# A three-layer feature-interaction tower over 512 samples: 17 parts, first and last of 16 samples, instead of 16 parts of 32

### What does this kernel compute?

```python
e = jnp.stack([tbl_0[ids[:, 0]], ..., tbl_31[ids[:, 31]]], axis=1)   # (512, 32, 16) float32
xk = x0 = e
outs = []
for W in (W0, W1, W2):                       # (32, 32, 64), (32, 64, 64), (32, 64, 64)
    xk = jax.nn.relu(jnp.einsum('bmd,bhd,mhk->bkd', x0, xk, W))
    outs.append(jnp.sum(xk, axis=2))
z = jnp.concatenate(outs, axis=1)            # (512, 192)
h = jnp.concatenate([z, dense_ctx], axis=1)  # (512, 208)
h = jnp.maximum(h @ W_top1 + b_top1, 0.0)    # (512, 512)
h = jnp.maximum(h @ W_top2 + b_top2, 0.0)    # (512, 256)
y = h @ W_top3                               # (512, 1)
```

### What was edited?

The parts become 17: the first and the last have 16 samples, 15 between them have 32. A short part has 256 columns, so that its operations are half as long. Layer 2 of part 0 comes ahead of layer 1 of part 1, and all products of part 0 are on VectorE. The gathers, the groups given to GpSimd and the slots' former readers are listed anew, and the small layers run five times, over 112, 128, 128, 96 and 48 samples.

```diff
-PARTS, C, S = 16, 4, 8
-PW = C * S * D
...
+C = 4
+SIZES = [4] + 15 * [8] + [4]
+PARTS = len(SIZES)
...
-PLAIN, LATE = (4, 8), (12, 13, 14)
+PLAIN, LATE = (2, 6, 10), (13, 14, 15)
 
 GATHER_AHEAD = 3
-GATHERS = [10, 7, 7, 7, 7, 10, 7, 7, 7, 10, 7, 7, 7, 4, 0, 0, 0]
-MLP_PARTS = 4
+GATHERS = [5, 7, 7, 10, 7, 7, 7, 10, 7, 7, 7, 10, 7, 7, 3, 0, 0, 0]
+
+HIDS = N1 // P + N2 // P + 1
+CHUNKS = [(0, 3), (4, 7), (8, 11), (12, 14), (15, 16)]
...
             yield 1, it
         if it + 1 < PARTS:
             yield 0, it + 1
-        if it > 0:
+        if it == 0:
+            yield 2, 0
+        if it > 1:
             yield 2, it - 1
...
 def on_pool(layer, part, g):
     if layer == 1:
-        return g == 3
+        return g == 3 and part > 0
     if layer == 2:
-        return (g == 3 and part not in PLAIN) or (g == 2 and part in LATE)
+        return (g == 3 and part > 0 and part not in PLAIN) or (g == 2 and part in LATE)
     return False
...
+def former_readers(part, g):
+
+    was = part - WIDE_SLOTS
+    return [(2, was, n) for n in range(4) if was >= 0
+            and n * width(was) < (g + 1) * width(part) and g * width(part) < (n + 1) * width(was)]
+
+
+def mlp_after(layer, part):
+
+    for chunk, (first, last) in enumerate(CHUNKS[:-1]):
+        if (layer, part) == (1, last + 2):
+            return 1, chunk
+        if (layer, part) == ((0, last + 3) if last + 3 < PARTS else (2, last + 1)):
+            return 2, chunk
+        if (layer, part) == ((2, last + 1) if last + 3 < PARTS else (2, last + 2)):
+            return 3, chunk
+    return None
...
-            gather(0, GATHER_AHEAD * S)
+            gather(0, BEGIN[GATHER_AHEAD])
...
-                            mm = nc.tensor.matmul(ps_y[K * c:K * c + K, bank, 0:HALF], weights,
-                                                  moving[:, c * HALF:(c + 1) * HALF],
+                            mm = nc.tensor.matmul(ps_y[K * c:K * c + K, bank, 0:half], weights,
+                                                  moving[:, c * half:(c + 1) * half],
```

More of the change, by code:

```diff
@@ L15, with width, samples @@
 N1, N2 = 512, 256
-PARTS, C, S = 16, 4, 8
-PW = C * S * D
-HALF = PW // 2
-RUN = S * D
-SAMPLES = C * S
+C = 4
+SIZES = [4] + 15 * [8] + [4]
+PARTS = len(SIZES)
+BEGIN = [sum(SIZES[:n]) for n in range(PARTS + 1)]
+PW = C * max(SIZES) * D
+def width(part):
+    return C * SIZES[part] * D
+def samples(first, last):
+    return slice(C * BEGIN[first], C * BEGIN[last + 1])
 TILES0 = 5
@@ L53, with part_of @@
 PRODUCTS = [(layer, part, g) for layer, part in STAGES for g in range(len(GROUPS[layer]))]
+def part_of(column):
+    return next(part for part in range(PARTS) if column < BEGIN[part + 1])
 def on_pool(layer, part, g):
     if layer == 1:
-        return g == 3
+        return g == 3 and part > 0
     if layer == 2:
-        return (g == 3 and part not in PLAIN) or (g == 2 and part in LATE)
+        return (g == 3 and part > 0 and part not in PLAIN) or (g == 2 and part in LATE)
     return False
@@ L87, in pool_done @@
     return sum(STAGES.index(x[:2]) <= upto for x in POOL_PRODUCTS)
+def former_readers(part, g):
[11 more added lines that the diff above has]
+    return None
 def build(nc, ins, out):
-    rows = nc.dram_tensor("x0_rows", (PARTS, 2 * F, PW), F32, kind="Internal").ap()
+    rows = nc.dram_tensor("x0_rows", (PARTS, 2 * F * PW), F32, kind="Internal").ap()
     with ExitStack() as ctx:
@@ L106, in build @@
         base = [sb(f"base{s}", [P, PW]) for s in range(2)]
-        wide = [sb(f"wide{s}", [P, TILES, PW]) for s in range(WIDE_SLOTS)]
+        wide = [sb(f"wide{s}", [P, TILES * PW]) for s in range(WIDE_SLOTS)]
         z = sb("z", [P, ZSLOTS, 4, PW])
@@ L162, in build, with tiles, by_tile @@
         block = ctx.enter_context(nc.Block())
-        def flat(t, a, b):
-            return t[:, a:b, :].rearrange("p t c -> p (t c)")
+        def tiles(part, a, b):
+            return wide[part % WIDE_SLOTS][:, a * width(part):b * width(part)]
+        def by_tile(run, part):
+            return run.rearrange("p (t c) -> p t c", c=width(part))
         @block.sync
@@ L171, in park @@
             def park(part):
[L172 to L175, removed]
+                sp.wait_ge(rows_in[part], 16 * SIZES[part])
+                run = SIZES[part] * D
+                sp.dma_start(bass.AP(rows.tensor, part * 2 * F * PW, [[run, P], [F * width(part), 2], [1, run]]),
+                             x0[:, BEGIN[part] * D:BEGIN[part + 1] * D].unsqueeze(1).broadcast_to([P, 2, run])
+                             ).then_inc(rows_parked[part], 16)
             def load_base(part):
@@ L181, in load_base @@
                     sp.wait_ge(x0_ready, part - 1)
-                sp.dma_start(base[part % 2][:],
-                             bass.AP(rows.tensor, part * 2 * F * PW, [[PW, F], [0, 4], [1, PW]])
+                pw = width(part)
+                sp.dma_start(base[part % 2][:, 0:pw],
+                             bass.AP(rows.tensor, part * 2 * F * PW, [[pw, F], [0, 4], [1, pw]])
                              ).then_inc(base_in[part % 2], 16)
             def load_wide(part):
+                pw = width(part)
                 for g in range(4):
-                    if part >= WIDE_SLOTS:
-                        former = (2, part - WIDE_SLOTS, g)
+                    for former in former_readers(part, g):
                         if on_pool(*former):
@@ L193, in load_wide @@
                             sp.wait_ge(z_vector, DVE_PRODUCTS.index(former) + 1)
-                    sp.dma_start(flat(wide[part % WIDE_SLOTS], 4 * g, 4 * g + 4),
-                                 bass.AP(rows.tensor, (part * 2 * F + 4 * g) * PW, [[PW, F], [4 * PW, 4], [1, 4 * PW]])
+                    sp.dma_start(tiles(part, 4 * g, 4 * g + 4),
+                                 bass.AP(rows.tensor, part * 2 * F * PW + 4 * g * pw,
+                                         [[pw, F], [4 * pw, 4], [1, 4 * pw]])
                                  ).then_inc(wide_in[part % WIDE_SLOTS][g], 16)
@@ L204, in _ @@
                     load_base(part + 1)
-            sp.wait_ge(hid_ready, (N1 // P + N2 // P + 1) * (PARTS // MLP_PARTS))
+            sp.wait_ge(hid_ready, HIDS * len(CHUNKS))
             sp.dma_start(out.rearrange("b one -> one b"), y_row[0:1, :]).then_inc(out_done, 16)
@@ L220, in gather @@
                         x0[:, n * D:(n + 1) * D], None, ins["tables"],
-                        bass.IndirectOffsetOnAxis(ap=idx[:, n:n + 1], axis=0)).then_inc(rows_in[n // S], 16)
+                        bass.IndirectOffsetOnAxis(ap=idx[:, n:n + 1], axis=0)).then_inc(rows_in[part_of(n)], 16)
             def multiply(layer, part, g):
@@ L233, in multiply @@
                     one = x2_copy[part % 2]
-                nc.gpsimd.tensor_tensor(z_own[:, n % OWN_SLOTS], one[:].unsqueeze(1).broadcast_to([P, 4, PW]),
-                                        wide[part % WIDE_SLOTS][:, 4 * g:4 * g + 4, :], ALU.mult).then_inc(z_pool, 1)
-            gather(0, GATHER_AHEAD * S)
+                pw = width(part)
+                nc.gpsimd.tensor_tensor(z_own[:, n % OWN_SLOTS, :, 0:pw],
+                                        one[:, 0:pw].unsqueeze(1).broadcast_to([P, 4, pw]),
+                                        by_tile(tiles(part, 4 * g, 4 * g + 4), part), ALU.mult).then_inc(z_pool, 1)
+            gather(0, BEGIN[GATHER_AHEAD])
             for it in range(PARTS + 1):
-                first = GATHER_AHEAD * S + sum(GATHERS[:it])
+                first = BEGIN[GATHER_AHEAD] + sum(GATHERS[:it])
                 for product in POOL_PRODUCTS:
@@ L242, in _ @@
                         multiply(*product)
-                gather(first, first + GATHERS[it] // 2)
+                gather(first, first + (GATHERS[it] + 1) // 2)
                 for product in POOL_PRODUCTS:
@@ L246, in _ @@
                         multiply(*product)
-                gather(first + GATHERS[it] // 2, first + GATHERS[it])
+                gather(first + (GATHERS[it] + 1) // 2, first + GATHERS[it])
         @block.vector
@@ L256, in reduce01 @@
                 dve.wait_ge(both_ready, 4 * (part + 1))
-                nc.vector.tensor_reduce(pooled01[:, part * SAMPLES:(part + 1) * SAMPLES],
-                                        both[part % 2][:].rearrange("p (s d) -> p s d", d=D),
+                nc.vector.tensor_reduce(pooled01[:, samples(part, part)],
+                                        both[part % 2][:, 0:width(part)].rearrange("p (s d) -> p s d", d=D),
                                         AX_X, ALU.add).then_inc(reduced01, 1)
@@ L262, in reduce2 @@
                 dve.wait_ge(x3_ready, 2 * (part + 1))
-                nc.vector.tensor_reduce(pooled2[0:K, part * SAMPLES:(part + 1) * SAMPLES],
-                                        x3[0:K].rearrange("p (s d) -> p s d", d=D),
+                nc.vector.tensor_reduce(pooled2[0:K, samples(part, part)],
```

(90 more changed lines are left out.)

### What does the profiler show before the change?

How to read it: one execution, slowest core, us unless ns; L and a number is a source line. 1 busy time by engine, 2 the same in 40 slices (tenths; PEclk the granted TensorE clock), 3 DMA queues, 4 the chain that set the end, 5 groups by cost and what they waited for, 6 DMA issues and landing times. The chain is left out here.

```text
span 345.1 us, 6193 instructions
## 1 busy us (share of the span) xinstructions
PE 290.9 (84%) x2512; PEld 185.2 (54%) x2512; DVE 276.7 (80%) x160; ACT 149.6 (43%) x397; POOL 273.1 (79%) x166
## 2 busy tenths in 40 slices
PE   0004848999999999999999999999999999979985
PEld 0002525655555556666565666665656567556654
DVE  0014919999999999799999999799999985498830
ACT  1003172737273636437272729154545455280412
POOL 4777878899899897895989887977989995958930
PEclk9999696999999999999999999999999999999999
DMA  7486979596958394939476767649394920840000
GB/s 210 96 298 247 378 230 385 205 398 217 344 200 328 112 383 129 402 111 331 180 273 256 281 256 279 265 152 372 99 378 152 391 79 19 322 198 1 2 0 2
DMA packets 21807, 77.30 MB, mean 224 GB/s; under 512 B 4145, under 2 KB 11185, under 8 KB 13458
## 3 DMA queue, kind: packets, MB, share of 16 engines
q1 hardware_dynamic: 16018, 73.47, 55.8%
q0 software_dynamic: 4096, 1.06, 2.8%
q10 hardware_dynamic: 1664, 2.36, 2.4%
HBM read 74.78 MB, written 2.10 MB: 223 GB/s over the span
## 5 line engine op out<-in xcount | busy, mean ns | idle before, releaser
L290 DVE TENSOR_TENSOR z<-ps_x,wide 128x2048 f32<-128x2048 f32 x111 | 248.3, 2282 | 41.2 <-DMA wide<-x_rows 24.0
L444 PE MATMUL ps_y<-z,w 128*64 128x256 f32 x1776 | 211.7, 390 | 46.4 <-DVE z L290 46.1
L444 PEld LDWEIGHTS ps_y<-z,w 128*64 128x64 f32 x1776 | 128.1, 140 | 122.1 <-issue 49.8
L234 POOL TENSOR_TENSOR z_own<-x_copy,wide 128x2048 f32<-128x2048 f32 x33 | 150.5, 4566 | 19.1 <-PE ps_y L444 10.2
L219 POOL DMA_INDIRECT x<-in_tables_dram,idx x128 | 122.0, 953 | 35.3 <-issue 34.3
L322 ACT ACTIVATE ps_x<-ps_y 64x256 f32<-64x256 f32 x128 | 45.7, 357 | 117.0 <-PE ps_y L444 114.3
L444 PE MATMUL ps_y<-z_own,w 128*64 128x256 f32 x528 | 62.1, 379 | 0.0
L322 ACT ACTIVATE x_copy<-ps_y 64x256 f32<-64x256 f32 x128 | 48.5, 379 | 3.2
L444 PEld LDWEIGHTS ps_y<-z_own,w 128*64 128x64 f32 x528 | 38.1, 137 | 18.9
L322 ACT ACTIVATE x<-ps_y 64x256 f32<-64x256 f32 x32 | 12.2, 380 | 44.6 <-PE ps_y L444 44.2
L322 ACT ACTIVATE both<-ps_y 64x256 f32<-64x256 f32 x64 | 24.2, 379 | 1.6
(11 more groups left out here) (12 smaller groups left out, 18.1 us busy)
## 6 DMA issues: line engine op xcount, KB each, us to landing
wide<-x_rows SPq DMA_DIRECT2D x64, 1024.0 KB, 8.8
base<-x_rows SPq DMA_DIRECT2D x16, 256.0 KB, 2.9
x<-in_tables_dram,idx POOLq DMA_INDIRECT x128, 4.5
x_rows<-x SPq DMA_DIRECT2D x16, 128.0 KB, 1.8
w<-in_w_dram ACTq DMA_DIRECT2D x1, 1024.0 KB, 7.7
top<-in_W_top_dram ACTq DMA_DIRECT2D x1, 512.0 KB, 8.0
top1a<-in_W_top_dram ACTq DMA_DIRECT2D x1, 256.0 KB, 7.0
w<-in_w_pairs_dram ACTq DMA_DIRECT2D x1, 160.0 KB, 2.6
```

The costliest lines, as they stand in the source:

```text
L234: nc.gpsimd.tensor_tensor(z_own[:, n % OWN_SLOTS], one[:].unsqueeze(1).broadcast_to([P, 4, PW]), wide[part % WIDE_SLOTS][:, 4 * g:4 * g + ...
L290: nc.vector.tensor_tensor(z[:, n % ZSLOTS], one.unsqueeze(1).broadcast_to([P, 4, PW]), wide[part % WIDE_SLOTS][:, a:b, :], ALU.mult).then_ ...
L444: mm = nc.tensor.matmul(ps_y[K * c:K * c + K, bank, 0:HALF], weights, moving[:, c * HALF:(c + 1) * HALF], start=t == 0, stop=t == total - 1)
```

### How fast was the old version?

| quantity | before |
|---|---|
| median of 3 runs | 346.78 us (345.57 to 347.65) |
| the profiled execution | 346.86 us, span 345.1 us |
| PE busy | 290.9 us (84%), 2512 matmul passes |
| VectorE busy (DVE) | 276.7 us (80%) |
| GpSimd busy (POOL) | 273.1 us (79%) |
| ScalarE busy (ACT) | 149.6 us (43%) |
| 111 VectorE products, 128x2048 each | 248.3 us, 2282 ns each |
| 33 GpSimd products, 128x2048 each | 150.5 us, 4566 ns each |
| 128 gathers on GpSimd | 122.0 us, 953 ns each |
| `wide` loads, 64 of 1 MB | 8.8 us from issue to landing (median) |

### What happened to the run time?

The edit cost 5.4% of the run time.

The changed kernel takes 364.98 us (median of 4 runs, 363.96 to 366.48) against 346.29 us before (four runs now, three when the prediction was written): a ratio of 1.054 (95% interval 1.048 to 1.060), 18.7 us slower. The profiled execution has a span of 361.8 us, 16.7 us more than before.

What follows compares the result with a forecast made beforehand. The prediction took the middle as bound by TensorE, closely followed by VectorE, so only start and end could shorten. Terms of -11.8, +10 and -3 us gave about -5 us: 341.5 us, from 336.0 to 347.0.

Steps and rivals of the forecast that it cites:

- the stretch from layer 1 of part 1 to layer 1 of part 2: Between those two layers: open chain adds about 4 us, layer 2 already done takes away 7; 3 us shorter.
- the sum: Whole kernel: -11.8 us at the start, +10 back, -3 at the end, about -5 us.
- Start: Up to layer 1 of part 1: fewer gathers, less `wide` and layer 2 done early bring it 11.8 us forward.
- The open chain in front of layer 1 of part 2: Behind layer 0 of part 2: without layer 2 of part 0, matmuls and ReLU stand open, about 4 us lost.
- The 7 us that the layer already done takes away: After layer 1 of part 1 starts: layer 2 of part 0, already done, saves 7 us.
- The middle: 200 to 300 us: bound by TensorE (95.83 of 100 us busy), closely followed by VectorE; the change hardly shortens it.
- 4 us for one more round of the small layers: In the busy middle: four small-layer rounds instead of three cost 4 us of TensorE.
- The last short part: Beyond the start of layer 1 of part 1: the last short part adds 9 us.
- End: After the last layers: smaller final work saves perhaps 1 us, TensorE trails VectorE by about 2 us less; 3 us shorter.
- The way to slower that was named: Every second part: later gathers make `wide` late, 2 us each time, about 351 us; chance of slower overall 0.12.

### Why was the prediction wrong?

It forecast 341.5 us, 5 us faster, and 18.7 us slower was measured. **The main cause is ScalarE's fixed order.** Moving layer 2 of part 0 ahead of layer 1 of part 1 also moved, unseen in the diff's changed lines, the copy of part 3's base that ScalarE does right behind that layer. ScalarE then stood 14.44 us until that base had landed, with two stages' ReLUs ready behind it, and VectorE stood 14.76 us, TensorE 14.93 us. With this copy alone put one stage later, the kernel took 354.9 us, 10.1 us less. The Trainium skill, on the page "Perfetto Trace Analysis", section "Tensor Engine Instruction (MATMUL, LD_WEIGHTS)", notes that ScalarE, VectorE and GpSimd are strict FIFO; the trace agrees, with a ReLU at 61.01 us whose matmuls had ended by 51.74.

In the forecast's terms the step that failed is the one for the stretch from layer 1 of part 1 to layer 1 of part 2. It was to become 3 us shorter (a chain open for 4 us, less 7 us of work taken away) and became 8.2 us longer, which is 11 of the 21.5 us by which the span missed the sum. Point by point:

- Start, 11.8 us earlier to layer 1 of part 1 (50.62 to the estimated 39 is 11.6): right in kind, 9.6 us measured. Halving the first part's gathers brought its rows out 2.8 us earlier, not 5: the write of the rows follows the last of the needed gathers by 4.6 us (8.30 to 12.90), against 2.35 us before (13.31 to 15.66). Why is not shown.
- The open chain in front of layer 1 of part 2, "about 4 us": this is the step that failed. It was sized by matmuls and ReLU alone, which is what is left when the copy is out of the way (3.59 us), and it left out what else stood in ScalarE's order. 14.76 us were measured.
- The 7 us that the layer already done takes away: right as work, VectorE is busy 10.0 us in this stretch instead of 16.9. The waits ate it; even with the copy out of the way the stretch takes 16.5 us against 17.4 before.
- The middle, "bound by TensorE" with 4 us for one more round of the small layers: the bound was read from an average, and the round was put in the wrong place. A turn (layer 1 of a part, layer 0 of the next, layer 2 of the one before) without a round takes 17.40 us, and VectorE works for 17.34 of them; only in the turns of a round does it wait for TensorE. The middle has as many rounds as before, and yet from part 2 to part 13 it took 206.4 us instead of 200.1. There the change had put three of layer 2's fourth products on VectorE instead of on GpSimd (2.2 us each), all in turns without a round, where the kernel before had two, both in turns of a round. There they cost next to nothing: the two turns of a round take 39.1 us with a fourth product and without. With two in these turns, the third back on GpSimd and the gathers listed to match, the stretch took 200.65 us and the kernel 358.3 us, 6.7 us less.
- The last short part, 9 us of work: 8.2 us measured from layer 1 of part 13 to the last reduction of `both`.
- End, 3 us shorter: wrong in sign, 3.8 us longer. Of this, 3.3 us lie ahead of the last matmul of the layers, which ends 8.9 us behind the last reduction of `both` instead of 5.6. Behind it 0.4 us were lost, 1.6 us to a lower clock of TensorE (below) less what shorter operations gave back. A kernel with its last part alone cut in two, otherwise in the order of the kernel before, took 5.0 us more than the kernel before. The added round falls among the last matmuls and takes 3.9 us of the chain that ends last, about the 4 us that the forecast gave it in the middle; and a round over fewer samples is no shorter (below).
- The way to slower that was named, gathers too late for `wide` (351 us): not what happened. VectorE's waits for `wide` behind its first product are 4.5 us in all, against 3.5 before, and with three gathers more ahead the kernel took 364.25 us, the same. The 351 us don't follow from the forecast's own figures either: 2 us in every second part are some 16 us, not 9.5.

The sum closes to within 1 us: with the copy and the fourth products mended, 348.8 us were measured, where 365.0 less 10.1 and 6.7 gives 348.2. What remains, 2.3 us by the traces (347.4 against 345.1), is the end's 5 us less about 3 us that the short first part brings; that 3 us is a difference of runs, not a run of its own.

### What carries over to other kernels?

When a stage is moved in a fixed order, list for every engine what hangs on that stage, copies and prefetches for later parts too: a wait for a load that was harmless at one place blocks all work behind it at another. Put long operations of one engine into the turns in which it waits for another anyway, and move them together with what made these turns. Cutting the last piece smaller pays only if the work behind it gets shorter with it.

### What did the runs show of the hardware?

- A round over fewer samples took TensorE as long as a full one. The 16 passes of its first layer ran from 336.53 to 338.55 us over 128 samples before the change and from 352.31 to 354.27 us over 48 after it. The passes of the three layers, with 64 columns of weights, did get shorter: 32 of them took 3.62 us over 256 columns and 1.92 us over 128. The Trainium skill, page "TensorE: Matmul & The Clock Gate", section "LDWEIGHTS (loading the stationary operand)", has the load's time go by the columns of the weights; the trace agrees, the small layers' passes with 128 columns of weights following each other every 0.12 us at either width, those with 64 every 0.06 us over 128 columns.
- TensorE's clock fell while TensorE stood. In the changed kernel it stood from 54 to 69 us; the granted clock was 0.50 (1.2 GHz) from 60 to 66 us, and the 16 passes over 256 columns that came next took 3.34 us. At 1.00 (2.4 GHz) they take 1.95. The same level came at the end: 16 passes over 48 samples took 3.65 us with 0.50 granted from 356 to 360 us, against 2.05 us over 128 samples before. That is 1.6 us of the longer end. What lowered the clock there stays open: TensorE had waited 0.74 and 0.97 us just before, while in the kernel before, behind waits of 1.64 and 1.23 us, 1.00 was granted until 344 us.
- A write of 128 KB issued right behind 4 MB of loads on the same queue took 12.9 us until what waits for it went on, against a median of 2.1 us from issue to landing in the same run. That it was the queue that held it was not tested by itself.
